# Second layer: the norm of the mixed rows moved from ScalarE to VectorE, and the last distances split around the copy of the chosen rows

**Profile.** How to read it: one execution, slowest core, us unless ns; L and a number is a source line. 1 busy time by engine, 2 the same in 40 slices (tenths; PEclk the granted TensorE clock), 3 DMA queues, 4 the chain that set the end, 5 groups by cost and what they waited for, 6 DMA issues and landing times.

```text
span 437.5 us, 8705 instructions
## 1 busy us (share of the span) xinstructions
PE 375.2 (86%) x2209; PEld 282.0 (64%) x2210; DVE 288.9 (66%) x882; ACT 267.7 (61%) x602; POOL 224.8 (51%) x233
## 2 busy tenths in 40 slices
PE   0759988999899999999857489798989898999995
PEld 0647766777689999998546147465655556574744
DVE  2766788878645565555873567786858585868561
ACT  1686565767623443343543859596977969595942
POOL 1451302777626666657320462746576776746450
PEclk9999999999989999999996869999999999999999
DMA  8894030111146666661700000000000000000001
GB/s 262 311 175 42 1 97 13 49 43 48 46 118 174 179 195 196 184 190 60 202 4 1 1 0 1 1 24 0 28 0 25 0 24 0 24 0 1 25 10 38
DMA packets 33161, 30.54 MB, mean 70 GB/s; under 512 B 3073, under 2 KB 26370, under 8 KB 33010
## 3 DMA queue, kind: packets, MB, share of 16 engines
q1 hardware_dynamic: 28992, 22.15, 20.2%
q0 software_dynamic: 2272, 4.67, 3.1%
q10 hardware_dynamic: 1874, 3.45, 2.1%
HBM read 20.93 MB, written 9.34 MB: 69 GB/s over the span
## 4 chain that ended last, share of the span: by engine, by line
PE 41%; ACT 20%; DVE 12%; issue 10%; POOL 9%; DMA 6%; SPq 1%; DVEq 0%; ACTq 0%; POOLq 0%
PE psum L996 8%; POOL xs_sorted L484 8%; PE psum L1004 8%; PE psum L1119 6%; ACT xn_tok L747 5%; ACT v_tok L747 4%; DMA x_tok<-in_x 4%; PE psum L1066 3%; PE psum L1114 3%; PE psum L937 2%; ACT probT L804 2%; PE psum L1071 2%; DVE score L1307 1%; PE psum L913 1%; DMA g_rows<-ys,row_token 1%
## 5 line engine op out<-in xcount | busy, mean ns | idle before, releaser
L501 POOL DMA_INDIRECT g_rows<-ys,row_token x39 | 41.3, 1060 | 25.1 <-issue 10.7
L484 POOL DMA_INDIRECT xs_sorted<-xn_tok,slot x32 | 35.4, 1107 | 34.5 <-DVE slot L1294 25.0
L666 ACT ACTIVATE score<-score,nmax 128x1024 f32<-128x1024 f32 (+7 forms) x32 | 24.8, 774 | 32.6 <-DVE nmax L1308 32.5
L996 PE MATMUL psum<-xsT,g_all 128*128 128x128 f32 x312 | 44.0, 286 | 0.0
L795 ACT ACTIVATE projT_sb<-psum,cols 128x512 f32<-128x512 f32 x32 | 22.0, 687 | 35.7 <-PE psum L1119 35.7
L1004 PE MATMUL psum<-projT_sb,hT 128*128 x312 | 43.3, 282 | 0.1
L937 PE MATMUL psum<-v_tok,probT 128*128 (+1 forms) x288 | 39.3, 283 | 4.7 <-ACT probT L671 4.3
L996 PEld LDWEIGHTS psum<-xsT,g_all 128*128 128x128 f32 x312 | 39.3, 198 | 1.6 <-issue 1.1
L937 PEld LDWEIGHTS psum<-v_tok,probT 128*128 128x128 f32 x288 | 35.3, 195 | 7.4 <-issue 5.3
L709 ACT ACTIVATE xnT_stage<-psum 128x128 f32<-128x128 f32 x39 | 10.8, 277 | 47.1 <-PE psum L1004 47.1
L1004 PEld LDWEIGHTS psum<-projT_sb,hT 128*128 128x128 f32 x312 | 37.8, 191 | 1.2 <-issue 0.5
(11 more groups left out here) (204 smaller groups left out, 919.8 us busy)
## 6 DMA issues: line engine op xcount, KB each, us to landing
g_all<-in_fc SPq DMA_DIRECT2D x39, 256.0 KB, 3.0
xs_sorted<-zeros SPq DMA_DIRECT2D x1, 2515.5 KB, 18.4
xs<-xs_sorted SPq DMA_DIRECT2D x39, 64.5 KB, 2.4
x_tok<-in_x SPq DMA_DIRECT2D x4, 512.0 KB, 11.3
projT_sb<-in_projT ACTq DMA_DIRECT2D x1, 2048.0 KB, 10.8
g_all<-g_rows SPq DMA_DIRECT2D x8, 256.0 KB, 5.2
out<-probT SPq DMA_DIRECT2D x4, 256.0 KB, 2.3
out<-score SPq DMA_DIRECT2D x4, 256.0 KB, 2.2
```

The source lines that it names most:

```text
L484: pool.indirect_dma_start(out=xs_dram, out_offset=bass.IndirectOffsetOnAxis(ap=slot[:, i:i + 1], axis=0), in_=xn_tok[:, i, :], in_offset=N ...
L501: pool.indirect_dma_start(out=g_dram, out_offset=bass.IndirectOffsetOnAxis(ap=row_token[u][:, :], axis=0), in_=ys[u][:, :], in_offset=None ...
L996: ins = pe.matmul(tile_of(bank[2 + u % 2], k), tile_of(fc_stage[u], k), xsT[u % 2][:, :], start=True, stop=True)
```

**Timings so far.**

| what | before |
|---|---|
| time, median of 3 runs | 438.14 us (437.37 to 438.16) |
| the profiled execution's own time | 439.29 us |
| its span | 437.5 us |
| PE busy | 375.2 us (86%) |
| DVE busy | 288.9 us (66%) |
| ACT busy | 267.7 us (61%) |
| POOL busy | 224.8 us (51%) |
| one chunk, 331.60 to 354.89 us | 23.29 us: PE 21.79, DVE 17.13, ACT 18.79, POOL 16.25 busy |
| the chunk after it, 354.89 to 378.47 us | 23.58 us: PE 21.56, DVE 17.18, ACT 18.52, POOL 15.42 busy |

**Computes.**

```python
x = L0_attn_x
xn = _layernorm(x)
s = causal_attention(xn)                  # 4 x 1024 x 1024 scores
g = _silu(top1_of_8_experts(xn))
x = x + s * g
xn = _layernorm(x)                        # the "mixed rows" are x here
# s: 16 heads, 4 points each, weights softmax(aw), samples between neighbouring rows of 14,
#    weight of row r: relu(1 - |y - r|), and relu(1 - |x|) on the other axis
s = _L1_attn_ref(xn, ...)
# g: wi (128 -> 512), LoRA of 8 experts (rank 16), top 2 chosen by a gate, relu, wo (512 -> 128)
g = _silu(_L1_ffn_ref(xn, ...))
x = x + s * g
```

**Modification.** The norm of the mixed rows is one VectorE step (the helper normalise, which the first layer has used) within point_weights, between the product of the point weights with the hats in x and their division by the sum; ScalarE has no norm and the shift is gone. The rows 8 to 13 of the distances on ScalarE are split into 8 to 11, ahead of chosenT_out, and 12 and 13, behind ff_tanhs. In a chunk of ScalarE row_values_out and xT_out stand ahead of the last hats.

```diff
--- before.py
+++ after.py
@@ -200,7 +200,6 @@
         stats = [sb(f"stats{u}", [P, GROUP, 6]) for u in range(2)]
         mv = [sb(f"mv{u}", [P, GROUP, 2]) for u in range(2)]
         rstd = [sb(f"rstd{u}", [P, GROUP]) for u in range(2)]
-        shift = sb("shift", [P, GROUP])
         xn_stage = [sb(f"xn_stage{u}", [P, GROUP, D]) for u in range(2)]
         xnT_stage = [sb(f"xnT_stage{u}", [P, GROUP * P]) for u in range(2)]
 
@@ -718,26 +717,16 @@
                     square(t + 1, (t + 1) % 4)
                 y_tanhs(t, t % 4)
 
-            def mixed_norm(c):
-
-                if not isinstance(c, int) or c:
-                    act.wait_ge(xn2_turned, c)
-                act.wait_ge(shift_ready, c + 1)
-                for t in range(GROUP):
-                    ins = act.activation(xn2[:, t, :], token_tile(x_tok, GROUP * c + t), ACT.Identity,
-                                         bias=shift[:, t:t + 1], scale=rstd[0][:, t:t + 1])
-                ins.then_inc(xn2_ready, 1)
-
             def xT_out(c, k):
                 act.wait_ge(xn2_turned, c + 1)
                 act.activation(xT[k], turned_bank(c), ACT.Copy).then_inc(xT_ready, 1)
 
-            attention(ATT1, False, {5: lambda: mixed_norm(0), 6: lambda: xT_out(0, 0)})
-
-
-            def distances(c, k, part):
-
-                first, last = ROW_PARTS[part]
+            attention(ATT1, False, {6: lambda: xT_out(0, 0)})
+
+
+            def distances(c, k, part, rows=None):
+
+                first, last = rows or ROW_PARTS[part]
                 if part == 0:
                     act.wait_ge(y_ready, c + 1)
                     if not isinstance(c, int) or c >= 2:
@@ -745,7 +734,8 @@
                         act.wait_ge(pairs_ready, c - 1)
                 for r in range(first, last):
                     ins = act.activation(sample_rows(k, r, r + 1), y_tok, ACT.Abs, bias=const("row_of")[:, r:r + 1])
-                ins.then_inc(abs_ready, 1)
+                if last == ROW_PARTS[part][1]:
+                    ins.then_inc(abs_ready, 1)
 
             def hats(c, k, part):
 
@@ -810,13 +800,11 @@
 
             def chunk(b, k, first=False, last=0):
                 c = 2 * b + k
-                if first:
+                if k == 0 and not first:
+                    row_values_out(b)
+                if last < 2:
                     xT_out(c + 1, 1 - k)
                 hats(c, k, 2)
-                if k == 0 and not first:
-                    row_values_out(b)
-                if last < 2 and not first:
-                    xT_out(c + 1, 1 - k)
                 relu1(c)
                 if last < 2:
                     loraT_out(c + 1)
@@ -827,11 +815,11 @@
                     hats(c + 1, 1 - k, 1)
                 sumsT_out(c)
                 if last < 2:
-                    distances(c + 1, 1 - k, 2)
+                    distances(c + 1, 1 - k, 2, (8, 12))
                     chosenT_out(c + 1)
                 ff_tanhs(c, k)
-                if last < 1:
-                    mixed_norm(c + 2)
+                if last < 2:
+                    distances(c + 1, 1 - k, 2, (12, ROWS))
 
             loraT_out(0)
             gate_exps(0)
@@ -841,7 +829,6 @@
             chosenT_out(0)
             hats(0, 0, 0)
             row_values_out(0)
-            mixed_norm(1)
             hats(0, 0, 1)
             distances(0, 0, 2)
             chunk(0, 0, first=True)
@@ -1395,15 +1382,15 @@
                 row_moments(x_tile(c))
                 row_stats()
 
-            def mixed_shift(c):
-
-                if not isinstance(c, int) or c:
-                    dve.wait_ge(xn2_ready, c)
+            def mixed_norm(c):
+
+                if not isinstance(c, int) or c:
+                    dve.wait_ge(xn2_turned, c)
                 dve.wait_ge(rstd_ready, GROUPS + c + 1)
-                dve.scalar_tensor_tensor(shift[:, :], mv[0][:, :, 0], -1.0, rstd[0][:, :], ALU.mult, ALU.mult).then_inc(shift_ready, 1)
-
-
-            attention(ATT1, False, {5: lambda: mixed_stats(0), 6: lambda: mixed_shift(0)})
+                normalise(x_tile(c), xn2, 0, GROUP).then_inc(xn2_ready, 1)
+
+
+            attention(ATT1, False, {5: lambda: mixed_stats(0), 6: lambda: mixed_norm(0)})
 
 
             dve.memset(hidden[96:P, 0:C], 1.0)
@@ -1468,13 +1455,15 @@
                     dve.tensor_tensor(rows_w2.rearrange("p (r h) -> p r h", h=HEADS), over(const("head_of"), ROWS),
                                       each(values[:, :], HEADS), ALU.mult).then_inc(rows_ready, 1)
 
-            def point_weights(c):
+            def point_weights(c, norm=True):
 
                 dve.wait_ge(cat_exp_ready, c + 1)
                 steps.link(dve.tensor_reduce(cat_sum[:, :], aw.rearrange("p (m q) -> p m q", q=POINTS), AX.X, ALU.add))
                 steps.link(dve.reciprocal(cat_rec[:, :], cat_sum[:, :]))
                 dve.wait_ge(hat_x_ready, c + 1)
                 steps.link(dve.tensor_tensor(aw, aw, hat_x, ALU.mult))
+                if norm:
+                    mixed_norm(c + 1)
                 if not isinstance(c, int) or c:
                     dve.wait_ge(pool_pairs_ready, 2 * c)
                 dve.tensor_tensor(by_head(weight), by_head(aw), per_point(cat_rec[:, :]), ALU.mult).then_inc(w_ready, 1)
@@ -1529,15 +1518,12 @@
                 if last < 1:
                     mixed_stats(c + 2)
                 if last < 2:
-                    point_weights(c + 1)
-                if last < 1:
-                    mixed_shift(c + 2)
+                    point_weights(c + 1, norm=last < 1)
 
             token_parts(0, 0)
             choices(0, 0)
             mixed_stats(1)
             point_weights(0)
-            mixed_shift(1)
             chunk(0, 0, first=True)
             chunk(0, 1)
             with dve.Fori(1, BATCH - 1) as b:
```

**After the run.** The edit saved 2.5% of the run time.

| | before | after |
|---|---|---|
| time, median (lowest to highest) | 438.16 us (437.37 to 442.17), 5 runs | 428.06 us (427.52 to 429.81), 5 runs |
| the profiled execution's own time | 439.29 us | 429.81 us |
| its span | 437.5 us | 427.9 us |
| ratio of the times | | 0.9754, 95% interval 0.9714 to 0.9795 |

The account below looks back on a forecast made before the run. ScalarE was taken to pace the second layer's eight chunks, its copies setting TensorE's starts. Gains of 2.5 + 2.7 (start of layer) + 2.5 (seven chunks) = 7.7 us off 438.1 gave a forecast of 430.5 us, range 425.5 to 434.5.

Parts of the forecast that it names:

- First step: Start of second layer: probT copied before the norm, first transposes waiting for VectorE's norm alone, near 230.4; about 2.5 us less.
- Second step: Before the first chunk: ScalarE loses 1.33 us waiting and 1.65 us norm ahead of the xT copy; about 2.7 us less.
- Third step: Later chunks: two fewer distance rows ahead of chosenT, worth 0.83 us; 0.3 to 0.4 us counted in each of seven, 2.5 us.
- the give-back: In the chunks: later weights and hats could make y 0.5 to 1 us late, and the chunk gives its gain back.
- The collision: In the chunks: weights come some 1.3 us later for GpSimd, so VectorE's sample weights meet GpSimd's and may delay y.
- The way to the other side: Collision puts y over 1.6 us late in every chunk, seven times 0.9 us lost: about 439.5 us; chance of slower 0.07.

Follow-up runs that it names:

- both parts: Kernel before with norms of chunks 0 and 1 on VectorE, later ones on ScalarE behind the tanh, distances split, xT ahead of last hats: 428.88 us beside 439.05.

**Why the prediction came out right, and which of its terms were off.**

The main cause of the 10.1 us (438.16 to 428.06) is ScalarE's order. It runs its steps in program order, and the change takes away, or puts later, steps that stood ahead of the copies that TensorE waits for. The traces put 4.9 us of it at the start of the layer and 3.5 us in the chunks, less 0.2 us between; the rest arose ahead of the change. With the first two norms alone moved to VectorE the kernel took 433.6 us, and with all norms left on ScalarE but the first two put later in its order 435.2 us, both beside 439.3 us of the kernel before. With all of the change but the split of the distances it took 434.5 us.

- **The forecast was 430.5 us, between 425.5 and 434.5; measured was 428.1.** Direction and range held. The sum was 7.7 us; the traces show 8.2 us from the first statistics on, and the medians 10.1. The sum is nearer than its terms were: 0.6 us too much in the first, 0.3 and 1.0 us too little in the others, and 0.2 us lost between, which no term had.
- **First step: ScalarE copies probT only behind the first norm; with the norm on VectorE the first transposes of the layer start near 230.4 us, 2.5 us gained.** The mechanism was right, the size 1.9 us. The transpose that makes probT was done at about 226.0 us and it was copied at 230.77; after, at 224.58, and TensorE's product was done well before the norm. VectorE's norm took 3.18 us for the 1.3 us priced, as it ran beside two GpSimd products; where GpSimd was idle it took 1.11 us. It ended 6.2 us behind the statistics, near ScalarE's 5.9 us: the gain is the order, not a faster norm. So the layer's first transposes started 6.2 us behind the statistics, for 8.2 before, and 0.8 us later than forecast. In a second trace of the same kernel they started as early but took 0.66 us for 1.11, at a granted clock of 1.00 for 0.50, and the step gave 2.4 us. That the order brings it was shown with the norm left on ScalarE, but behind the copy: this stretch took 6.6 us, for 7.4 us after and 9.3 before. The Trainium skill, page "PSUM — Partial Sum Buffer", section "Engine vs sequencer instructions", calls ScalarE's queue a strict first in, first out; the trace agrees, with a copy 4.8 us behind its transpose.
- **Second step: 1.33 us of waiting and 1.65 us of norm ahead of the copy of xT, 2.7 us.** Measured 2.97 us (13.85 to 10.88 us between the two copies). With the norm left on ScalarE and only moved behind the hats of rows 4 to 7, 1.17 us of it came.
- **Third step: the split brings 0.8 us in each of seven chunks, and the later weights and hats take half of it: 2.5 us in all.** This term was too small; measured were 3.5 us. The 0.8 us were right: with the norm kept on ScalarE and the split made, the distance between ScalarE's loraT copies (one a chunk, which time the chunks) of one chunk and the next fell by 0.79 us in five cases of six and by 0.40 us in the first, and the chunks gave 5.0 us. With the norm on VectorE and no split they gave nothing (184.57 us against 184.48). So the split carries that gain, and the norm on VectorE in the chunks costs 1.4 to 1.5 us of it. The later hats were there in the kernel that gave 5.0 us, and so took nothing beyond that. What was mis-sized is the half that was to be handed back: it was under a third.
- **What the give-back is.** The collision was foreseen and came: point weights behind 1.1 us of norm, GpSimd's last step on top of VectorE's sample weights, 4.10 us for 2.89, y late, ScalarE waiting 0.47 us. VectorE's last step there took 1.68 us in seven chunks of eight, for 0.96 with the norm on ScalarE. What was wrong is how often it costs time: beside the kernel with the norm kept, the distance between the loraT copies from chunk 2 on grew by 0.59 us in one case and 0.11 us in another, and in the rest by 0.01 us. The greater part, 0.81 us, came behind the last of these copies, where TensorE waits 0.91 us for VectorE's hidden values for 0.25 us.
- **The way to the other side**, y over 1.6 us late in every chunk, 0.9 us lost seven times and about 439.5 us (those terms make 439.2), did not come: ScalarE waits for y in one chunk alone, 0.47 us in one trace and 0.48 us in the other.
- **The parts that the prediction has no term for.** The medians differ by 10.1 us, those of a second comparison on one chip by 9.1 us (429.98 and 439.05), and the traces by 8.2 us from the first statistics of the mixed rows on. Those statistics began 1.4 us earlier, behind stages that nothing of the change touches; over eight traces of seven kernels, the changed ones among them, they wander from 222.5 to 225.0 us. That this is chance was not shown. And in the second trace of the kernel after, the stretch from the statistics to the end is 202.5 us, 10.0 us less than before: from the copy of xT to that of loraT of chunk 0 it took 3.2 us where the first trace took 5.1, at a granted clock of 1.00 for 0.64. The kernel before has one trace only, with 4.9 us there, as at the lower clock. So between two traces at like clocks the gain from the statistics on is 8.2 us, and the clock alone moved a single execution by some 2 us.

A run of both parts with ScalarE's norm kept in the chunks took 179.6 us from the copy of xT of chunk 1 to the end, where the change took 181.0 and 181.3 us in two traces and the kernel before 184.5: the two gains add, and in the traces the norm in the chunks was 1.4 us better off on ScalarE, ahead of the two late distance rows. The medians, 428.9 us (426.5 to 431.7) and 430.0 us (427.2 to 431.4), do not separate the two.

**What to carry to other kernels.**

Look in an engine's fixed order for a step that waits or works ahead of a copy that others wait for; putting that copy first can bring as much as moving the step to another engine. In a chunked loop only what stands on the chain counts: 1.65 us of norm taken from ScalarE brought nothing, two distance rows of 0.4 us each put later brought 0.8 us a chunk. A collision of two engines costs only where one of them stands on the chain: here it came in seven chunks of eight and cost more than 0.2 us in two places only. Before a step is moved to VectorE, look at which GpSimd steps wait behind it, since the delay may make the two meet.

**What the runs showed of the hardware.**

- VectorE's norm of four tiles of 128x128 took 1.11 us with GpSimd idle and 3.18 us across GpSimd's two products of 128x512 (1.30 and 1.26 us). In a second trace of the same kernel it began 1.04 us behind the start of the first product instead of 0.05 us, and took 2.16 us.
- TensorE's granted clock in the 7 us behind the first transposes of the layer was 0.64 in one execution and 1.00 in another of the same program, and the stretch from xT to loraT took 5.11 or 3.16 us. The clock's two levels are 1.2 and 2.4 GHz. In the slower execution it was at the full level through the products on probT (226.33 to 227.49 us, granted clock 1.00), fell to the lower one during the wait of 2.28 us for the norm, and was at 0.50 from the first transpose until past 235 us. In the faster one it had been at the lower level before, 0.51 from 223.10 to 226.40 us, and was full from the products on probT at 226.91 us on, through a wait of 0.92 us and on to 236.81 us.
- VectorE's first statistics of the mixed rows, which stand behind the stage of the experts and most of the last attention tiles, began up to 2.5 us apart in traces of kernels with the same code up to there. In part it arose in the stage of the experts: GpSimd's first gather of their results (g_rows) started between 127.7 and 130.1 us, where the first scatter to them (xs_sorted) had started between 95.3 and 95.6 us.
